# Edge counts of the graph stage: four 32-row products side by side

### Which function is being tuned?

```python
sim = jnp.tanh(adj * simlar)                    # simlar is adj here
filt = sim * (adj > 0)
vals, idx = jax.lax.top_k(filt, 350)            # keep the 350 strongest of a row
...
h2 = jnp.tanh(h @ W_proj + b_proj)
feat = relu(new_adj @ (h2 @ W_gcn) + b_gcn)
x = x + feat
```

### What was edited?

The four count products of a unit are given 32 columns of ones each, and write to the four 32-row quarters of the PSUM bank, tile `u` of every unit to quarter `u`. Each row of quarter `u` holds the count over the tiles `u` of all units. Once a chunk VectorE copies the whole bank to SBUF (`quarter`), and one fp32 product with a column of 1/32 adds the 128 rows into one row of `head_ps`, a bank that is free by then; VectorE then makes the counts from that row, at unit 6 of the next chunk. The product waits for the copy, and TensorE's chunk start no longer waits for the counts but for the copy.

```diff
--- before.py
+++ after.py
@@ -199,6 +199,8 @@
         edges = s.sbuf("edges", [P, RING, UNIT, W], FP8)
         feat = s.sbuf("feat", [P, 2, W])
         counts = s.sbuf("counts", [1, N])
+        quarter = s.sbuf("quarter", [P, 2, W])
+        thirty_second = s.sbuf("thirty_second", [P, 1])
         head_ps = s.psum("head_ps", [P, 4, W])
         feat_ps = s.psum("feat_ps", [P, 2, W])
         count_ps = s.psum("count_ps", [P, 2, W])
@@ -215,6 +217,7 @@
         x_ready = s.sem("x_ready")
         stored = s.sem("stored")
         edges_out = [s.sem(f"edges_out{r}") for r in range(RING)]
+        quarter_ready, counts_mm = s.sem("quarter_ready"), s.sem("counts_mm")
 
         def each_chunk(eng, run):
 
@@ -265,9 +268,17 @@
                 pe.wait_ge(g_ready, CHUNKS)
                 pe.wait_ge(const_ready, 1)
 
+                def add_quarters(c, cc):
+                    pe.wait_ge(quarter_ready, c + 1)
+                    if c >= 2:
+                        pe.wait_ge(counts_ready, c + 1)
+                    nc.tensor.matmul(head_ps[0:1, cc, :], thirty_second[:, :], quarter[:, cc, :],
+                                     start=True, stop=True).then_inc(counts_mm, 1)
+
                 def run(c, cc, tail):
                     pe.wait_ge(feat_ready, c + 1)
-                    pe.wait_ge(counts_ready, c + 1)
+                    if c >= 2:
+                        pe.wait_ge(quarter_ready, c - 1)
                     for k in range(UNITS):
                         pe.wait_ge(sim_ready, c * UNITS + (k + 1))
                         for u in range(UNIT):
@@ -278,11 +289,14 @@
                         pe.wait_ge(mask_ready, c * UNITS + (k + 1 + RING))
                         for u in range(UNIT):
                             j = k * UNIT + u
-                            last = nc.tensor.matmul(count_ps[:, cc, :], ones[:, :], edges[:, k % RING, u, :],
-                                                    start=j == 0, stop=j == TILES - 1)
+                            last = nc.tensor.matmul(count_ps[32 * u:32 * u + 32, cc, :], ones[:, 0:32],
+                                                    edges[:, k % RING, u, :], start=k == 0, stop=k == UNITS - 1)
                         last.then_inc(mask_used, 1)
+                        if k == 4 and tail:
+                            add_quarters(c - 1, 1 - cc)
 
                 each_chunk(pe, run)
+                add_quarters(CHUNKS - 1, (CHUNKS - 1) % 2)
 
             @block.scalar
             def _(act):
@@ -312,6 +326,7 @@
 
             @block.vector
             def _(dve):
+                nc.vector.memset(thirty_second[:, :], 1.0 / 32)
                 nc.vector.memset(ones[:, :], 1.0).then_inc(const_ready, 1)
                 dve.sem_inc(square_ready, RING)
                 dve.sem_inc(mask_ready, RING)
@@ -330,11 +345,17 @@
                 def take_chunk(c, cc):
                     cs = bass.ds(c * W, W)
                     dve.wait_ge(mask_used, c * UNITS + (UNITS + 4))
-                    nc.vector.tensor_scalar(counts[0:1, cs], count_ps[0:1, cc, :], -1.0, float(N),
-                                            ALU.mult, ALU.add).then_inc(counts_ready, 1)
+                    if c >= 2:
+                        dve.wait_ge(counts_mm, c - 1)
+                    nc.vector.tensor_copy(quarter[:, cc, :], count_ps[:, cc, :]).then_inc(quarter_ready, 1)
                     dve.wait_ge(feat_ready, c + 3)
                     nc.vector.tensor_tensor(x[:, cs], feat[:, cc, :], x[:, cs],
                                             ALU.add).then_inc(x_ready, 1)
+
+                def take_counts(c, cc):
+                    dve.wait_ge(counts_mm, c + 1)
+                    nc.vector.tensor_scalar(counts[0:1, c * W:(c + 1) * W], head_ps[0:1, cc, :], -1.0, float(N),
+                                            ALU.mult, ALU.add).then_inc(counts_ready, 1)
 
                 def run(c, cc, tail):
                     for k in range(UNITS):
@@ -349,9 +370,12 @@
                                                 ALU.not_equal, saturate=False).then_inc(mask_ready, 1)
                         if k == 2 and tail:
                             take_chunk(c - 1, 1 - cc)
+                        if k == 6 and tail:
+                            take_counts(c - 1, 1 - cc)
 
                 each_chunk(dve, run)
                 take_chunk(CHUNKS - 1, (CHUNKS - 1) % 2)
+                take_counts(CHUNKS - 1, (CHUNKS - 1) % 2)
 
         keep_strongest(nc, s, x_dram, adj_rows, identity_dram, counts, hidden, xn, adj, x, feat, g, bg,
                        head_ps, feat_ps)
```

### What does the profiler show before the change?

The page is one execution under the profiler, slowest core; times in us unless marked ns, Lnnn a source line. Parts: engine busy times, 40 slices in busy tenths (PEclk is TensorE's granted clock), DMA queues, the critical chain, the costliest instruction groups (busy, mean ns, idle before and its releaser), DMA issues. The chain is left out here.

```text
span 2287.6 us, 21844 instructions
## 1 busy us (share of the span) xinstructions
PE 1836.1 (80%) x7765; PEld 1038.6 (45%) x7765; DVE 1443.4 (63%) x1732; ACT 1200.5 (52%) x1353; POOL 539.1 (24%) x437
## 2 busy tenths in 40 slices
PE   7899996557877564299999999999999965208995
PEld 2444441435666413155555555555555521206774
DVE  2788883435555225677778977987798733207782
ACT  2344441444544014687777777777777721105551
POOL 0000000372666301100004000300130020474883
PEclk7999997787888766599999999999999986559997
DMA  2799980733333421600131013101210001824444
GB/s 110 220 306 307 301 263 5 97 77 80 107 100 101 133 77 56 219 28 26 45 100 49 31 45 100 49 31 54 82 49 31 26 23 46 96 76 116 135 133 134
DMA packets 175475, 232.32 MB, mean 102 GB/s; under 512 B 33029, under 2 KB 138757, under 8 KB 166277
## 3 DMA queue, kind: packets, MB, share of 16 engines
q1 hardware_dynamic: 165382, 210.31, 31.8%
q0 software_dynamic: 9984, 20.60, 3.1%
HBM read 168.72 MB, written 62.14 MB: 101 GB/s over the span
## 5 line engine op out<-in xcount | busy, mean ns | idle before, releaser
L1492 ACT ACTIVATE rows_masks<-rows_u,attn_big_gap 128x1024 fp8e4<-128x1024 f32 x640 | 681.6, 1139 | 142.1 <-PE rows_sel_ps L1372 136.2
L1372 PE MATMUL rows_sel_ps<-rows_masks,attn_vz 128*102 128x512 fp8e4 x2048 | 483.7, 382 | 30.4 <-DVE rows_masks L1551 30.4
L1372 PEld LDWEIGHTS rows_sel_ps<-rows_masks,attn_vz 128*102 128x102 bf16 x2048 | 254.5, 127 | 260.3 <-issue 77.8
L1551 DVE TENSOR_TENSOR rows_masks<-rows_masks,rows_edges 128x1024 int32<-128x1024 int32 x256 | 328.4, 1283 | 16.9 <-ACT rows_masks L1492 16.9
L1536 DVE TENSOR_SCALAR rows_masks<-rows_u,attn_gap 128x1024 fp8e4<-128x1024 f32 x384 | 296.2, 799 | 14.1 <-PE rows_sel_ps L1372 11.2
L1378 PE MATMUL rows_pair_ps<-rows_edges,attn_vz 128*102 128x512 fp8e4 x1024 | 257.6, 379 | 0.0
L821 POOL DMA_INDIRECT results<-ffn_y_rows,ffn_slot_rows x184 | 235.2, 1278 | 53.5 <-issue 50.0
L275 PE MATMUL graph_feat_ps<-graph_sim,graph_g 128*128 128x512 f32 x512 | 231.8, 596 | 5.0 <-ACT graph_sim L305 5.0
L663 PE MATMUL ffn_up_ps<-ffn_xt_high,ffn_wt 128*128 128x512 f32 (+1 forms) x460 | 183.2, 459 | 59.9 <-issue 48.9
L305 ACT ACTIVATE graph_sim<-graph_sim 128x2048 f32<-128x2048 f32 x64 | 122.4, 1913 | 157.7 <-DVE graph_sim L343 157.7
L1385 PE MATMUL rows_hole_ps<-rows_holes,attn_feats 128*128 128x512 fp8e4 x768 | 197.1, 379 | 0.0
(11 more groups left out here) (198 smaller groups left out, 2287.2 us busy)
## 6 DMA issues: line engine op xcount, KB each, us to landing
graph_adj<-adj SPq DMA_DIRECT2D x64, 1024.0 KB, 7.9
edge_bytes<-graph_edges SPq DMA_DIRECT2D x64, 256.0 KB, 8.3
rows_u<-u_rows SPq DMA_DIRECT2D x32, 512.0 KB, 5.1
rows_edges<-edge_bytes SPq DMA_DIRECT2D x32, 512.0 KB, 3.5
ffn_raw<-pack SPq DMA_DIRECT2D x24, 512.0 KB, 3.5
ffn_raw<-pack SPq DMA_DIRECT2D x23, 533.0 KB
ffn_slot_rows<-slots SPq DMA_DIRECT2D x46, 260.0 KB, 2.9
ffn_rows<-results SPq DMA_DIRECT2D x32, 256.0 KB, 5.2
```

What stands on the lines that cost most here:

```text
L1372: return nc.tensor.matmul(sel_ps[0:2 * PART, 2 * i + half, :], vz[:, j, h // 2, at:at + 2 * PART], masks[:, slot, j % 2, i, half * W:(half ...
L1492: last = nc.scalar.activation(masks[:, entry % RING, j, i, :], u[:, n % 2 * 2 + i, :], ACT.Sigmoid, bias=big_gap[:, 2 * e + j, h:h + 1], s ...
L1551: nc.vector.tensor_tensor(mine, mine, here.broadcast_to([P, 2, 2, CH // 4]), ALU.bitwise_and).then_inc(masks_ready, 1)
```

### How long did it take before?

| | |
|---|---|
| time, median of 3 runs (lowest to highest) | 2292.29 us (2291.56 to 2294.12) |
| profiled execution: its own time / its span | 2289.38 us / 2287.6 us |
| mean granted TensorE clock over the span | 0.88 |
| busy share: PE, DVE, ACT, POOL | 80%, 63%, 52%, 24% |
| graph stage, first to last square (L343) | 66.6 to 338.3 us, 64 units |
| L275 feature products (fp32, two instructions each) | x512, mean 596 ns, idle before them 5.0 us in all |
| L275 weight loads | x512, mean 192 ns |
| L281 count products | x256, median 379 ns |
| L343 squares (DVE) | x64, mean 2290 ns, idle before them 48.2 us, all released by PE L275 |
| L348 masks (DVE) | x64, median 1220 ns |
| L305 tanh (ACT) | x64, mean 1913 ns |
| L333 counts of a chunk (DVE, 1 x 512) | 672 ns |
| loads of `adj`, issue to landing | 1024 KB, median 8.0 us |
| stores of the masks, issue to landing | 256 KB, median 8.3 us |

### Did it help?

About level: a run takes 0.38% less time than it did.

| | before | changed |
|---|---|---|
| median of 6 runs (lowest to highest) | 2294.11 us (2291.56 to 2296.22) | 2285.6 us (2280.6 to 2290.38) |
| profiled execution: time / span | 2289.38 / 2287.6 us | 2290.38 / 2288.6 us |
| squares of the graph stage, first to last | 66.57 to 338.34 us | 65.79 to 331.85 us |
| the same square, one chunk later (middle chunks) | 34.37 us | 33.53 us |
| next layer norm's last constant is set | 360.23 us | 354.67 us |

The ratio of the runs is 0.9962, 95% interval 0.9946 to 0.9977: 0.2 to 0.5% faster, 5 to 12 us. In the two profiled executions the graph stage ends 5.56 us earlier, and yet the whole span is 1.0 us longer.

What follows compares the result with a forecast made beforehand. Two-buffer loop bounds the graph stage: 4.11 x 64 + 2.4 = 265 us against 275, 10 gained, 1.5 back at the end; memory would leave 7 less 1.5. Between them 8 us gained: 2284.5 us, range 2279 to 2291.

Steps and rivals of the forecast that it cites:

- TensorE sets the pace before the change: Graph stage: TensorE's features start 4.30 us apart, 3.43 for features and 0.87 for counts; VectorE is not the limit.
- Four side-by-side counts cost about 0.4 us, TensorE can turn in 3.85: Graph stage, from the attention stage's four products: counts about 0.4 us instead of 0.87, so TensorE could turn in 3.85.
- The loop through two `sim` buffers: Graph stage: square to tanh 2.33, tanh 1.91, features 3.60, weight load 0.19, hand-overs 0.2; 4.11 us a unit, 10 us gained.
- VectorE's tasks at each chunk cost up to 0.3 us a chunk: Graph stage: VectorE's work once a chunk was forecast to cost up to 0.3 us each chunk.
- 1.5 us are given back at the stage's end: Graph stage's end: copy (0.67), product (1.0) and hand-overs precede the reduction, against 0.5 us of counts saved; 1.5 us back.
- Memory may hold a unit at 4.19 us: Graph stage, third limit: DMA engines 1.00 busy at 313 GB/s, 1.31 MB a unit needs 4.19 us; gain 7 less 1.5 us.
- TensorE's idle time could cost it its clock: Graph stage, strongest way to end slower: some 6% idle, clock granted 0.9, 4.4 us a unit, about 2300 us; slower 0.07.

### Why the prediction came out, and which of its terms did not

The change made the kernel 0.2 to 0.5% faster, 2294.11 to 2285.6 us. The forecast was 8 us, to 2284.5. The cause: running four 32-column products side by side shortened a unit of the graph stage on TensorE from 4.30 to 3.96 us, the loop through the two `sim` buffers held the unit at 4.05, and in each chunk of eight units the adding of the quarters took back 1.13 of the 2.0 us so gained. A chunk went from 34.37 to 33.53 us.

- **TensorE sets the pace before the change.** Right: its groups followed each other at 4.30 us without idle time at the granted clock of 1.00, and the change of TensorE's work alone moved the stage.
- **Four side-by-side counts cost about 0.4 us, TensorE can turn in 3.85.** The counts themselves took 0.33. The step missed the other side of the switch: behind narrow products the features took 3.63 instead of 3.43 us, so TensorE turned in 3.96. The trace of the kernel before had that side too, around the attention stage's four 32-row products: the wide product ahead of them started 0.31 us before them, where wide products follow each other every 0.21. The cost belongs to going between 128 and 32 columns, not to running side by side: with all four products on the same 32 rows the features took 3.63 just so, and the unit 4.60 us. With three `sim` buffers and the counts of two units in one group, half as many switches, the features of two units took 7.06 instead of 7.26 us. The Trainium skill, TensorEngine Tiling (Array Packing), section Key Properties, says that a change of the tiling mode drains TensorE. The traces agree: the next group's weights, loaded 0.22 to 0.43 us ahead of its first product before the change, were loaded only as the group started, and the switch cost 0.20 us on the wide side and 0.12 beyond the product's 0.21 on the narrow one.
- **The loop through two `sim` buffers (square, tanh, features, and the buffer is free again) binds at 4.11 us a unit.** Right in kind, 4.05 in size: two units took 8.10 us, 2.33 from square to tanh, 1.91 of tanh, 3.70 of features and 0.16 for the hand-overs. The forecast had counted a weight load of 0.19 us beside the features, which lies within them, and the features 0.10 too short. With a third buffer TensorE turned in 3.96 us and was never idle, and the stage ended 7.3 us earlier.
- **VectorE's tasks at each chunk cost up to 0.3 us a chunk.** This is the term that failed; the chunk's extra work cost 1.13. In it, the copy of the quarters on VectorE cost 0.40: copy and addition to `x` take 1.2 us between two squares, where VectorE idles 0.5 to 0.7 us. Before the change two jobs as long stood there, beside 0.87 us of idle time, and delayed the next square too (the forecast took VectorE to idle before every square; it did before 55 of 64). But then TensorE set the pace and the loop gave the delay back at the next square; a loop that sets the pace itself could not. With the copy on ScalarE that delay was gone and the chunk took 33.13 us. The rest, about 0.7, is TensorE's adding product of 0.86 us, which the sum had only at the stage's end; VectorE's counts behind it are over 0.79 us before the square that comes late, and cost nothing. With copy, adding product and counts left out the chunk took 32.46 us, 8 x 4.05 and 0.06. The Trainium skill, TensorEngine Tiling (Array Packing), section PSUM Bottleneck, advises to spread the reading of PSUM over ScalarE and VectorE once TensorE is faster. The kernel with the copy on ScalarE agrees, with its 0.40 us a chunk.
- **1.5 us are given back at the stage's end.** Right: from the start of the last features to the next layer norm it was 18.5 us against 17.0.
- **Memory may hold a unit at 4.19 us.** Wrong. An engine share of 1.00 at 313 GB/s did not mean that no more could pass: with three `sim` buffers and the counts of two units together 343 GB/s passed at a share of 0.98, with loads landing in 7.9 us, as they did before the change (7.9, not 8.0). And 313 was the highest of the windows, which held 300 to 313; 1.31 MB a unit of 4.30 us is 305. The changed kernel's mean of 33.53 / 8 = 4.19 us is a coincidence.
- **TensorE's idle time could cost it its clock.** It did not: at 0.67 us idle in 30 the granted clock stayed at 1.00 (2.4 GHz).

The sum in the traces: 61 units from the third square to the last, 61 x 0.25 = 15.2 us, less 7 chunks' adding of 1.13, gives 7.3 us (measured 7.1). Up to the third square 0.6 us were lost: the first unit's features took 6.16 us instead of 5.19, since TensorE's clock came back later (below), though the stage began 0.8 us earlier. From the last square on the end gave back 0.9 (the last features came 0.6 us sooner behind it than before, and from them it was 1.5). That makes 5.6 us for the stage, where the prediction's terms for the loop and the end had 8.5. So the closeness of the whole, 8 us predicted and 8.5 measured (5 to 12 by the interval), is partly luck: the surplus over 5.6 us lies outside this stage, and later stages vary by more than that between executions.

### What carries over to other kernels?

- Price a mode change of TensorE on both sides: a group of narrow products between wide ones cost 0.32 us here beyond its own 0.21, so group narrow products, two units' worth at a time if the buffers allow.
- When one engine on a loop gets faster, take up the next bound before counting the gain (here a third buffer, 7.3 us), and price the small jobs anew: a delay that the loop gave back while another engine set the pace stays once the loop sets it.
- A reduction left for once a chunk is priced on every engine that carries it; here a single fp32 product and a copy a chunk took over half of the gain.

### What did the runs show of the hardware?

A busy share of the DMA engines near 1.00 said little on its own here: it was 1.00 at 313 GB/s before and 0.98 at 343 GB/s in the kernel with three buffers and paired counts. The time from issue to landing was 7.9 us in both, and VectorE's squares waited for no load in either.

The stage starts after some 5 us in which TensorE has no work, and its granted clock falls to 0.50 (1.2 GHz). When it returns differs from trace to trace. These are the first unit's features and the windows from 72 to 76 us (busy us of PE, PEld, DVE, ACT and POOL, then granted clock, DMA share, GB/s), in the kernel before:

```profile
70.94 5.19 PE L275 MATMUL graph_feat_ps<-graph_sim,graph_g 128*128 128x512 f32 x8 [5.02 <-ACT graph_sim L305]
...
72.00:74.00 2.00, 2.00 (x4) 0.94 (x3) 1.33 (x2) 1.78 (x1) 0.00 (x0) 0.50 0.92 369
74.00:76.00 2.00, 2.00 (x6) 0.70 (x5) 0.00 (x0) 0.13 (x1) 0.00 (x0) 1.00 1.09 381
```

and in the changed one:

```profile
70.16 6.16 PE L286 MATMUL graph_feat_ps<-graph_sim,graph_g 128*128 128x512 f32 x8 [5.02 <-ACT graph_sim L319]
...
72.00:74.00 2.00, 2.00 (x4) 0.97 (x3) 0.55 (x1) 1.35 (x1) 0.00 (x0) 0.50 0.93 364
74.00:76.00 2.00, 2.00 (x4) 0.57 (x3) 0.00 (x0) 0.00 (x0) 0.00 (x0) 0.71 1.11 419
```

The mean granted clock from 60 to 80 us was 0.91 in the kernel before, in the one with all counts in one quarter and in the one with the copy on ScalarE, and 0.83 in the other four. The clock's rise at 51 to 54 us, in TensorE's work that no kernel here changes, came at different moments too, so this is more likely a matter of the moment than of the change. With one trace of each kernel that is not shown.
